# Gate weights by a power on GpSimd, and two plus three PSUM banks for expert products issued three to eight in a row

### What is the reference?

```python
t = gamma * softmax(q @ k.T) @ v + x               # per image, 256 tokens
t = t + causal_linear_attention(ln(t), Q, E)        # 8 heads of 64
s = ln(t)
probs = softmax(s @ gate_w + gate_b)                # 16 experts
top_probs, top_idx = top_k(probs, 2)
top_probs = top_probs / sum(top_probs)
dispatch = sum(one_hot(top_idx, 16) * top_probs)
hidden = silu(s @ w1[e]) * (s @ w2[e])              # 64 -> 128, for each e
out = t + sum_e (hidden_e @ w3[e]) * dispatch_e     # 128 -> 64
```

### What was edited?

The exponential of the gate moves from ScalarE to GpSimd, as e to the power of the logit minus the largest logit. The two largest are taken from the logits, and the weights are the chosen experts' powers over one plus the power of the second. U2 gets a third bank; an up waits for the silu of two units before and for the times of three units before. The banks of the down sums and of the output move, two of them shared. The list SCHEDULE is ordered anew, front included; here is its part from the first gate on, and the rest of the diff cut to its core.

```diff
 SCHEDULE = (
...
-     ("causal", 3), ("gate", 0), ("carry", 2), ("logits", 0), ("copy gram", 3), ("gate exp", 0), ("carry", 3),
-     ("mask", 3), ("within", 2), ("gate top", 0), ("within", 3), ("copy y", 2), ("gate weights", 0), ("copy y", 3),
-     ("sum", 2), ("copy sum", 2), ("sum", 3), ("untranspose sum", 2), ("copy sum", 3), ("transpose weights", 0),
-     ("untranspose sum", 3), ("up", 0), ("residual 2", 2), ("up", 1), ("residual 2", 3), ("copy weights", 0),
-     ("rstd 2", 2), ("normalise 2", 2), ("rstd 2", 3), ("silu", 0), ("times", 0), ("transpose s2", 2),
-     ("spread weights", 0), ("weigh", 0), ("up", 2), ("silu", 1), ("times", 1), ("up", 3), ("silu", 2),
-     ("normalise 2", 3), ("transpose s2", 3), ("stack s2", 2), ("times", 2), ("silu", 3), ("weigh", 1),
-     ("times", 3), ("stack s2", 3), ("up", 4), ("silu", 4), ("up", 5), ("gate", 1), ("times", 4), ("weigh", 2),
-     ("silu", 5), ("up", 6), ("weigh", 4), ("times", 5), ("logits", 1), ("silu", 6), ("up", 7), ("times", 6),
-     ("down", 0), ("silu", 7), ("up", 8), ("times", 7), ("gate exp", 1), ("silu", 8), ("up", 9), ("weigh", 5),
-     ("weigh", 6), ("down", 1), ("silu", 9), ("times", 8), ("times", 9), ("up", 10), ("weigh", 8), ("up", 11),
-     ("silu", 10), ("gate top", 1), ("times", 10), ("silu", 11), ("weigh", 9), ("down", 2), ("up", 12),
-     ("times", 11), ("up", 13), ("silu", 12), ("times", 12), ("down", 3), ("up", 14), ("gate weights", 1),
-     ("silu", 13), ("times", 13), ("weigh", 10), ("down", 4), ("transpose weights", 1), ("weigh", 12),
-     ("weigh", 13), ("silu", 14), ("down", 5), ("times", 14), ("up", 15), ("copy weights", 1), ("up", 16),
-     ("weigh", 14), ("silu", 15), ("times", 15), ("silu", 16), ("down", 6), ("times", 16), ("spread weights", 1),
-     ("up", 17), ("silu", 17), ("up", 18), ("weigh", 16), ("times", 17), ("down", 7), ("silu", 18), ("times", 18),
-     ("up", 19), ("silu", 19), ("times", 19), ("up", 20), ("weigh", 17), ("up", 21), ("silu", 20), ("silu", 21),
-     ("down", 8), ("times", 20), ("up", 22), ("times", 21), ("weigh", 18), ("silu", 22), ("up", 23), ("silu", 23),
-     ("down", 9), ("weigh", 20), ("times", 22), ("times", 23), ("up", 24), ("up", 25), ("copy half", 0),
-     ("silu", 24), ("weigh", 21), ("weigh", 22), ("times", 24), ("down", 10), ("silu", 25), ("up", 26),
-     ("silu", 26), ("times", 25), ("weigh", 24), ("up", 27), ("times", 26), ("silu", 27), ("times", 27),
-     ("down", 11), ("weigh", 25), ("up", 28), ("up", 29), ("silu", 28), ("times", 28), ("silu", 29), ("weigh", 26),
-     ("times", 29), ("down", 12), ("up", 30), ("down", 13), ("output", 0), ("silu", 30), ("weigh", 28),
-     ("weigh", 29), ("times", 30), ("down", 14), ("add half", 0), ("up", 31), ("store half", 0), ("copy rest", 0),
-     ("gather", 0), ("silu", 31), ("weigh", 30), ("times", 31), ("last experts", 0), ("last experts", 1),
...
+     ("carry", 2), ("copy query", 3), ("gate", 0), ("logits", 0), ("causal", 3), ("within", 2), ("copy y", 2),
+     ("mask", 3), ("gate exp", 0), ("gate top", 0), ("carry", 3), ("within", 3), ("sum", 2), ("gate weights", 0),
+     ("transpose weights", 0), ("copy y", 3), ("copy weights", 0), ("sum", 3), ("copy sum", 2),
+     ("untranspose sum", 2), ("copy sum", 3), ("residual 2", 2), ("up", 0), ("untranspose sum", 3),
+     ("spread weights", 0), ("residual 2", 3), ("up", 1), ("rstd 2", 2), ("rstd 2", 3), ("normalise 2", 2),
+     ("silu", 0), ("silu", 1), ("times", 0), ("times", 1), ("weigh", 0), ("weigh", 1), ("up", 2), ("up", 3),
+     ("silu", 2), ("normalise 2", 3), ("up", 4), ("transpose s2", 2), ("transpose s2", 3), ("times", 2),
+     ("silu", 3), ("silu", 4), ("up", 5), ("weigh", 2), ("stack s2", 2), ("stack s2", 3), ("times", 3),
+     ("times", 4), ("up", 6), ("weigh", 4), ("silu", 5), ("times", 5), ("gate", 1), ("silu", 6), ("up", 7),
+     ("silu", 7), ("times", 6), ("times", 7), ("logits", 1), ("up", 8), ("up", 9), ("silu", 8), ("silu", 9),
+     ("up", 10), ("down", 0), ("times", 8), ("weigh", 5), ("weigh", 6), ("down", 1), ("times", 9), ("down", 2),
+     ("down", 3), ("weigh", 8), ("silu", 10), ("up", 11), ("up", 12), ("gate exp", 1), ("times", 10), ("silu", 11),
+     ("gate top", 1), ("gate weights", 1), ("silu", 12), ("transpose weights", 1), ("times", 11), ("times", 12),
+     ("copy weights", 1), ("weigh", 9), ("up", 13), ("up", 14), ("weigh", 10), ("silu", 13), ("times", 13),
+     ("silu", 14), ("up", 15), ("up", 16), ("weigh", 12), ("silu", 15), ("times", 14), ("up", 17), ("times", 15),
+     ("silu", 16), ("up", 18), ("down", 4), ("weigh", 13), ("down", 5), ("silu", 17), ("down", 6), ("weigh", 14),
+     ("times", 16), ("silu", 18), ("down", 7), ("up", 19), ("times", 17), ("spread weights", 1), ("weigh", 16),
+     ("copy half", 0), ("times", 18), ("up", 20), ("silu", 19), ("silu", 20), ("up", 21), ("times", 19),
+     ("silu", 21), ("weigh", 17), ("weigh", 18), ("times", 20), ("up", 22), ("weigh", 20), ("times", 21),
+     ("silu", 22), ("up", 23), ("silu", 23), ("up", 24), ("silu", 24), ("times", 22), ("times", 23), ("up", 25),
+     ("up", 26), ("weigh", 21), ("times", 24), ("silu", 25), ("down", 8), ("down", 9), ("silu", 26), ("weigh", 22),
+     ("down", 10), ("up", 27), ("weigh", 24), ("times", 25), ("weigh", 25), ("up", 28), ("times", 26), ("silu", 27),
+     ("weigh", 26), ("times", 27), ("up", 29), ("silu", 28), ("times", 28), ("silu", 29), ("times", 29),
+     ("weigh", 28), ("up", 30), ("silu", 30), ("output", 0), ("weigh", 29), ("down", 11), ("down", 12),
+     ("down", 13), ("down", 14), ("add half", 0), ("up", 31), ("times", 30), ("weigh", 30), ("copy rest", 0),
+     ("silu", 31), ("store half", 0), ("gather", 0), ("last experts", 0), ("times", 31), ("last experts", 1),
...
-U1_BANK, U2_BANK, Y_BANK, SHARED_BANKS = (0, 1), (2, 3), (4, 5), (6, 7)
...
+U1_BANK, U2_BANK, Y_BANK, OUT_BANK = (0, 1), (2, 3, 4), (5, 6), (7, 5)
...
@@ buffers @@
+        below = sb("below", [P, HTILES, EXPERTS + 1])
+        euler = sb("euler", [P, HTILES, EXPERTS + 1])
+        gp = sb("gp", [P, HTILES, EXPERTS + 1])
+        chosen = sb("chosen", [P, HTILES, EXPERTS])
...
@@ def _(pool) @@
+            pool.memset(euler[:], math.e)
...
+                if name == "gate exp":
+                    pool.wait_ge(lg_ready, i + 1)
+                    nc.gpsimd.tensor_tensor(gp[:], euler[:], below[:], ALU.pow).then_inc(gexp_done, 1)
...
@@ def _(act) @@
-                if name == "gate exp":
-                    act.wait_ge(lg_ready, i + 1)
-                    nc.scalar.activation(gp[:], lg[:], ACT.Exp).then_inc(gexp_done, 1)
...
@@ def _(dve) @@
-                    wait_step(nc.vector.tensor_reduce(lmax[:], lg[:], AX.X, ALU.max))
-                    nc.vector.tensor_tensor(lg[:], lg[:], lmax[:].unsqueeze(2).to_broadcast(spread),
+                    for t in range(HTILES):
+                        last = nc.vector.max(top8[:, t, :], lg[:, t, :])
+                    wait_step(last)
+                    nc.vector.tensor_tensor(below[:, :, 0:EXPERTS], lg[:], top8[:, :, 0:1].to_broadcast(spread), ALU.subtract)
+                    nc.vector.tensor_tensor(below[:, :, EXPERTS], top8[:, :, 1], top8[:, :, 0],
                                             ALU.subtract).then_inc(lg_ready, 1)
                 if name == "gate top":
-                    dve.wait_ge(gexp_done, i + 1)
-                    wait_step(nc.vector.tensor_reduce(gsum[:], gp[:], AX.X, ALU.add))
-                    wait_step(nc.vector.reciprocal(grec[:], gsum[:]))
-                    wait_step(nc.vector.tensor_tensor(probs[:], gp[:], grec[:].unsqueeze(2).to_broadcast(spread), ALU.mult))
-                    for t in range(HTILES):
-                        last = nc.vector.max(top8[:, t, :], probs[:, t, :])
-                    wait_step(last)
-                    wait_step(nc.vector.tensor_tensor(tsum[:], top8[:, :, 0], top8[:, :, 1], ALU.add))
-                if name == "gate weights":
-                    nc.vector.reciprocal(trec[:], tsum[:])
-
-                    wait_step(nc.vector.memset(top8[:, :, 2:8], -1.0))
+
+                    wait_step(nc.vector.memset(top8[:, :, 2:8], LOWEST))
                     for t in range(HTILES):
                         last = nc.vector.match_replace(out=rest[:, t, :], in_to_replace=top8[:, t, :],
-                                                       in_values=probs[:, t, :], imm_value=0.0)
+                                                       in_values=lg[:, t, :], imm_value=LOWEST)
                     wait_step(last)
-                    wait_step(nc.vector.tensor_tensor(dsel[:], probs[:], rest[:], ALU.subtract))
+                    nc.vector.tensor_tensor(chosen[:], lg[:], rest[:], ALU.is_gt)
+                if name == "gate weights":
+                    dve.wait_ge(gexp_done, i + 1)
+                    wait_step(nc.vector.tensor_scalar(tsum[:], gp[:, :, EXPERTS], 1.0, None, ALU.add))
+                    nc.vector.reciprocal(trec[:], tsum[:])
```

(94 more changed lines are left out.)

### What does the profiler show before the change?

How to read it: one execution, slowest core, us unless ns; L and a number is a source line. 1 busy time by engine, 2 the same in 40 slices (tenths; PEclk the granted TensorE clock), 3 DMA queues, 4 the chain that set the end, 5 groups by cost and what they waited for, 6 DMA issues and landing times.

```text
span 110.1 us, 1898 instructions
## 1 busy us (share of the span) xinstructions
PE 96.3 (87%) x620; PEld 52.0 (47%) x620; DVE 68.9 (63%) x208; ACT 51.6 (47%) x105; POOL 43.2 (39%) x57
## 2 busy tenths in 40 slices
PE   0359969999999999989793997989999999999991
PEld 0148958777677867756231521331332233322390
DVE  0346888893544735953944795999265848484651
ACT  4136777646316473066662388424134635334220
POOL 6872010202002320000509971944904994847600
PEclk9999999999999999999999999999999999999999
DMA  1379990000000000000199980000059993000112
GB/s 24 22 171 200 185 190 2 0 9 0 0 0 6 0 3 0 6 0 0 39 318 399 428 348 9 0 3 0 12 152 393 428 425 128 0 0 6 24 24 48
DMA packets 9515, 11.02 MB, mean 100 GB/s; under 512 B 6018, under 2 KB 8210, under 8 KB 8738
## 3 DMA queue, kind: packets, MB, share of 16 engines
q1 hardware_dynamic: 9410, 10.86, 31.8%
q0 software_dynamic: 96, 0.04, 0.7%
HBM read 10.57 MB, written 0.33 MB: 99 GB/s over the span
## 4 chain that ended last, share of the span: by engine, by line
PE 71%; DMA 10%; DVE 5%; ACT 5%; issue 3%; SPq 3%; DVEq 0%; ACTq 0%
PE bank L867 21%; PE bank L881 11%; PE bank L799 5%; PE bank L684 5%; DMA dbc<-dispatch_scratch 5%; PE bank L786 4%; PE bank L826 4%; PE bank L769 4%; DMA x_in<-in_x 4%; PE bank L811 3%; PE bank L743 3%; DMA dispatch_scratch<-dispT 2%; DVE uu L642 2%; PE bank L912 2%; PE bank L843 2%
## 5 line engine op out<-in xcount | busy, mean ns | idle before, releaser
L387 POOL TENSOR_TENSOR hid<-uu,dbc 128x512 f32<-128x512 f32 x24 | 30.9, 1308 | 18.9 <-DVE uu L642 15.3
L867 PE MATMUL bank<-s2T,w_in 64*128 64x512 f32 x128 | 32.8, 621 | 3.5 <-DVE uu L648 1.8
L476 ACT ACTIVATE sil<-bank 128x512 f32<-128x512 f32 x32 | 19.0, 597 | 26.0 <-PE bank L867 25.9
L642 DVE TENSOR_TENSOR uu<-bank,sil 128x512 f32<-128x512 f32 x24 | 16.3, 690 | 9.9 <-ACT sil L476 9.0
L867 PEld LDWEIGHTS bank<-s2T,w_in 64*128 64x128 f32 x128 | 10.8, 185 | 22.8 <-DVE uu L642 13.6
L377 POOL TENSOR_TENSOR rstd<-veps,neg_half 128x2 f32<-128x2 f32 x8 | 5.6, 700 | 39.5 <-DVE veps L504 39.5
L881 PE MATMUL bank<-hid,w_in 128*64 128x512 f32 x60 | 16.2, 618 | 0.0
L648 DVE TENSOR_TENSOR uu<-bank,dbc 128x512 f32<-128x512 f32 x8 | 5.5, 685 | 6.1 <-PE bank L867 3.8
L656 DVE TENSOR_TENSOR hid<-uu,sil 128x512 f32<-128x512 f32 (+1 forms) x9 | 8.0, 903 | 0.3
L591 DVE TENSOR_TENSOR omega<-bank,tri 128x512 f32<-128x512 f32 x8 | 5.1, 684 | 4.7 <-PE bank L786 4.7
L881 PEld LDWEIGHTS bank<-hid,w_in 128*64 128x64 f32 x60 | 3.0, 134 | 10.1 <-POOL hid L387 5.3
(11 more groups left out here) (118 smaller groups left out, 132.7 us busy)
## 6 DMA issues: line engine op xcount, KB each, us to landing
dbc<-dispatch_scratch SPq DMA_DIRECT2D x6, 1024.0 KB, 9.1
dbc<-dispatch_scratch SPq DMA_DIRECT2D x4, 512.0 KB, 4.5
w_in<-in_L_ffn_w SPq DMA_DIRECT2D x3, 512.0 KB, 7.7
out<-x SPq DMA_DIRECT2D x4, 64.0 KB, 1.7
x_in<-in_x SPq DMA_DIRECT2D x1, 192.0 KB, 3.9
q_in<-in_L_attn_Q SPq DMA_DIRECT2D x2, 64.0 KB, 3.5
e_in<-in_L_attn_E SPq DMA_DIRECT2D x1, 128.0 KB, 3.3
x_in<-in_x SPq DMA_DIRECT2D x1, 64.0 KB, 2.0
```

Source lines behind the costliest of these rows:

```text
L387: nc.gpsimd.tensor_tensor(hid[:, i % HID], uu[:, i % UU], dbc[:, e, :], ALU.mult).then_inc(hid_done, 1)
L476: nc.scalar.activation(sil[:, i % SIL], banks[U1_BANK[i % 2]][:], ACT.Silu).then_inc(sil_done, 1)
L642: nc.vector.tensor_tensor(uu[:, i % UU], banks[U2_BANK[i % 2]][:], sil[:, i % SIL], ALU.mult).then_inc(uu_done, 1)
L867: nc.tensor.matmul(banks[bank[i % 2]][:], w_in[rows, HIDDEN * e:HIDDEN * (e + 1)], s2T[rows, half * HALF:(half + 1) * HALF], start=True, s ...
```

### What were the times without the change?

| | before |
|---|---|
| times of two runs | 112.37 and 117.77 us, median 115.07 us |
| the profiled execution's own time | 111.88 us |
| its span on the core | 110.1 us |
| busy TensorE (PE) | 96.3 us, 87% |
| busy VectorE (DVE) | 68.9 us, 63% |
| busy ScalarE (ACT) | 51.6 us, 47% |
| busy GpSimd (POOL) | 43.2 us, 39% |
| granted TensorE clock | 1.00 |
| chain that ended last, share of PE | 71% |

### Faster or slower?

Change in run time: +15.4%.

The changed kernel takes 129.3 us (median of 11 runs, 128.72 to 130.36); the kernel before 116.24 us (10 runs, 111.98 to 121.13). In most executions the kernel before takes some 116 us or more, at a mean granted clock of 0.97 where that is on record, and in a few some 112 us at 1.00, and the ratio takes the few: 1.154, with a 95% interval of 1.147 to 1.162. The changed kernel is slower by any choice: its fastest run, 128.72 us, is 6% above the slowest of the kernel before.

What follows compares the result with a forecast made beforehand. From about 72 us to the end TensorE was taken as the bound. Terms 1.2 + 1.2 + 2 - 1 = 3.4 us off some 112.4 us gave 109.0 us, with a range of 105.5 to 114.0 us.

Steps and rivals of the forecast that it cites:

- the duration of the power: The gate's power on GpSimd over 68 columns: assumed to take 1 to 3 us, against 0.70 us for 2 columns.
- the way to slower: Power on GpSimd taking 8 us: TensorE stands some 4 us before each weights' transpose, kernel near 117 us.
- fewer restarts of runs of ups: On TensorE behind 72 us: some six runs of ups fewer, each restart some 0.20 us, give back 1.2 us.
- downs (two units' products with `w3`) in a row: On TensorE: four runs of downs instead of fifteen; eight joints at about 0.15 us give another 1.2 us.
- idle time: TensorE from 51.5 to 72.2 us: 2 us of 4.0 us idle go, by third U2 bank, earlier transpose, fewer table reloads.
- VectorE's lag: Eight ups in a row outrun VectorE, whose product takes 690 ns: about 1 us given back in waits.
- The table loads: Two activation table reloads go, counted within the 2 us won from TensorE's 4.0 us idle.
- The front: The reordered part of the list ahead of the experts was nearly gapless; nothing was counted there.

### Why was the prediction wrong?

It said 109.0 us, faster, with 114.0 us as the upper bound. The kernel takes 129.3 us. The main cause is the power on GpSimd over 68 columns: 11.25 us each, twice. With the exponential alone put back on ScalarE, and all else as changed, the kernel takes 106.25 us, 23 us less; with the power alone put into the kernel before, that one takes 128.25 us, 15.6 us more than the 112.65 us that the kernel before took at a granted clock of 1.00. TensorE's 18.8 us of waiting for the weights and 4.0 us of lower clock behind the waits are 22.8 of the 23 us.

**The step that failed** is the duration of the power. The prediction took 1 to 3 us for it, and gave 8 us and 117 us as the way to slower. No row bore out the 1 to 3 us. The kernel before had rows that did speak: its power of 2 columns took 0.70 us, and a subtraction of 64 columns on the same engine 0.32 us. If a power costs no more than that apart from its columns, at least 0.38 us of the 0.70 us are the two columns: as an estimate 0.19 us for a column, if the cost goes with the columns, and about 13 us for 68. It took 11.25 us; the four sizes measured since leave some 0.38 us apart from the columns, so the estimate was somewhat high. To expect 1 to 3 us for 68 columns is to read the 0.70 us as mostly a fixed cost, against that row. The Trainium skill, "GPSIMD Engine Reference", section 3.1, gives about 2.6 cycles per element at 1.2 GHz for plain arithmetic of two inputs; as an estimate that is 1.1 us for 512 columns, and the multiplication of 128x512 took 1.31 us in this trace, so it agrees roughly. Nothing of that holds for a power, which took 0.165 us for a column (11.25 us over 68), some sixty times the multiplication's 0.0026 us (1.31 us over 512).

**Where the wait lands** was seen rightly: TensorE goes through its list in order, and the transpose of the weights stands ahead of the last sum in the first half and between two ups in the second. It stood there for 18.8 us in all, 7.8 and 11.0 us, as against "some 4 us before each" in the slower case of the prediction. That case leaves TensorE some 4 us of other work beside a power of 8 us, so a power of 11.25 us would make it stand some 7 us; the first wait, 7.8 us, came near that. The second was longer because TensorE ran out of work 3.1 us after the power began (80.17 against 77.09 us), and because VectorE's four operations behind the power took 2.8 us there and 0.8 us behind the first.

**What was left out** is the clock. Behind the first wait TensorE was granted 0.50 of full speed, the lower of its two levels (1.2 GHz), from 57.4 to 62.5 us, and 0.67 in the mean from 91.1 to 99.6 us; in both cases it had done nothing for over 7 us before. The first up (one unit's products with `w1` and `w2`) then took 2.01 instead of 1.06 us, and six ups in a row 7.98 us, where they took 5.70 us with Exp back on ScalarE. With otherwise useless products filling the waits, the clock stayed at 1.00 and the kernel took 125.26 us: 4.0 us of the loss is clock, and it comes on top of the wait. The Trainium skill, "TensorE: Matmul & The Clock Gate", section "What's actually happening", says that the slow level is the default and activity lifts it; the trace agrees, with 0.50 behind the wait and 1.00 once it is filled. A stretch of low clock with TensorE busy, told of at the end, does not follow from that.

**The rest of the change gains, and more than was reckoned.** It was put at 3.4 us: 1.2 for fewer restarts of runs of ups, 1.2 for downs (two units' products with `w3`) in a row, 2 of idle time, less 1 for VectorE's lag. From the first up to the last product the kernel with Exp on ScalarE takes 50.4 us where the kernel before took 56.1 us; the whole takes 106.25 us where the kernel before took 112.65 us at a granted clock of 1.00. Of the 5.7 us, 2.7 are cheaper products (2.4 were expected; four downs in a row take 3.58 us, so each one behind the first costs 0.86 instead of 1.01 us, the 0.15 us that were guessed and that no row had shown) and 3.0 are idle time that has gone (2 were expected). The 1 us given back in waits never came: from 72.1 us on TensorE is busy 31.18 of 31.20 us. But eight ups in a row take 7.38 us, 0.90 us for each behind the first and not 0.86 us as in a pair; why is not shown. Order, banks and the new way of making the weights were not taken apart.

**The table loads** were counted among the gains: two of the three in the expert part go when Exp leaves ScalarE, and each took 1.28 us. The Trainium skill, "ScalarE: Activation LUTs", section "What ACT_TABLE_LOAD costs", gives 1283 ns for a load; the trace shows the same mean, 1283 ns. In the new order they cost nothing that shows: with them back the kernel took 106.25 us, the 3.0 us of idle time had gone all the same, and none of them is on that kernel's chain that ended last. Without them, with a power of only 4 columns, it took 107.62 us. In the kernel before they did stand on the chain, in a stretch whose idle time the prediction put down to the broadcast of the weights and to the weighings (start, length, what: the load for Exp, Exp, the load for silu, the next silu):

```profile
64.58 1.28 ACT L465
...
65.88 0.26 ACT gp L465
...
66.15 0.20 ACT L476
...
67.45 0.61 ACT sil L476
```

The second load lasted from 66.15 to 67.43 us, and the silu started 0.02 us behind it. What the old order would have gained without the loads was not tried.

**The front** was counted as nothing, and no loss by its new order shows. The first up starts at 52.9 us with Exp on ScalarE and at 51.6 us in the kernel before. Ahead of it two groups of products took 1.67 and 2.01 us at a low clock in that profiled execution, in place of 1.02 and 1.06 us in the changed kernel's: 1.6 us, more than the whole difference.

### What carries over to other kernels?

An operation that is known only at a tiny size has an unknown slope. Subtract what a plain operation of the same engine costs at a larger size, charge all the rest to the few columns, and take that as the price until a run shows less. Before moving a function off an engine because it must load a table, look whether the loads stand on the chain that ends last in the order that the kernel will have; and where only a few of the values are used, compute those: the power on 4 columns took 1.02 us where 68 took 11.25 us.

If TensorE must wait long for a chain through other engines, the wait can be paid twice, once as itself and once as slower products behind it: here 18.8 us, in waits of 7.8 and 11.0 us, and 4.0 us.

### What did the runs show of the hardware that was not expected?

- The power on GpSimd costs about the same for each column over the whole range that was seen: 0.703 us for 2 columns, 1.023 for 4, 10.55 for 64, 11.25 for 68. The slopes are 0.160, 0.159 and 0.175 us a column, and what is left for none is about 0.38 us.
- In the kernel with Exp on ScalarE the granted clock fell to 0.50 without any wait. Its windows around that place show TensorE busy all the time, before and while it happens:

```profile
36.00:40.00 4.00, 4.00 (x32) 2.76 (x32) 2.77 (x15) 1.89 (x6) 1.41 (x2) 0.95 0.00 2
40.00:41.00 1.00, 1.00 (x14) 0.24 (x6) 0.46 (x2) 0.08 (x1) 0.00 (x0) 0.50 0.00 0
41.00:43.10 2.10, 2.10 (x10) 1.28 (x10) 1.29 (x2) 0.00 (x0) 0.00 (x0) 0.53 0.00 0
43.10:45.90 2.80, 2.80 (x22) 2.34 (x25) 0.00 (x0) 1.64 (x4) 0.00 (x0) 1.00 0.00 0
```

Sixteen products of L786 take 1.67 us there and the eight of one query (L769) 2.01 us, against 1.02 and 1.06 us at full clock in the changed kernel, so 1.6 us are lost. Two other executions of this kernel had a mean granted clock of 1.00 (105.48 and 106.70 us), this one 0.98 (107.48 us): the stretch comes and goes. The kernel with the power on 4 columns shows 0.72 in the mean from 38 to 44 us, and the kernel with the whole power had no such dip there. What brings it about stays open.

- Some of VectorE's short operations on SBUF took far longer where GpSimd was weighing. In the changed kernel the sum and the selection of the weights took 1.22 and 1.15 us behind the second power, where GpSimd was weighing, and 0.17 and 0.19 us behind the first, where it stood. With Exp on ScalarE GpSimd weighed until 71.15 us: the sum, started at 69.93 us, took 1.25 us and ended at 71.18 us, and the selection behind it took 0.20 us. A comparison of 128x64 on VectorE beside the second power (from 77.62 us) took 0.22 us, so the power did not slow that one. Reciprocals (0.18 us) are not slowed beside a weighing either. No run took one engine's work away to test it.
